# Two attention and feed-forward layers on one core: more filler matmuls, another bank order, another order of the second quantised matmul, and stores by tile

## The edit

The third double bank of the first matmul comes in at hidden tile 6, not 4, and the two last input transposes follow tile 5, not 3. There are 10 filler matmuls ahead of the maximum, not 4, in bank 1. A small product for the scale and three for bias and scale of the second matmul go from VectorE to GpSimd, the mask's conversions come earlier and in four equal parts, and the rounding of one weight is cut into eight parts. In the second matmul TensorE takes block 1's first half ahead of `back(0)`; ScalarE normalises block 0 before it has converted the last six tiles of block 3, and VectorE has another order. The transposes of block 1 of the last layer come in pairs ahead of hidden tiles 6 and 7. The last block is stored tile by tile. The diff, without the new semaphores' names:

```diff
@@
         def hidden_bank(u):
-            return (1, 3, 6)[u % 2 if u < 4 else (u + 1) % 3]
+            return (1, 3, 6)[u % 2 if u < 6 else (u + 2) % 3]
         def tiles(blk, j=0, n=1):
@@
             sp.dma_start(b1e[:], b1_1).then_inc(d_f1, 16)
             sp.dma_start(b2erow[:], row(b2_1)).then_inc(d_f1, 16)
             out_v = out.rearrange("(t p) d -> p t d", p=P)
-            with sp.Fori(0, NBLK) as blk:
+            with sp.Fori(0, NBLK - 1) as blk:
                 sp.wait_ge(f_y, done(f_y, TPB * blk + TPB))
                 sp.dma_start(out_v[:, tiles(blk, 0, TPB), :], x3[:, tiles(blk, 0, TPB), :]).then_inc(stored, 16)
-            sp.wait_ge(stored, 16 * NBLK)
+            for t in range(NT - TPB, NT):
+                sp.wait_ge(f_y, done(f_y, t + 1))
+                sp.dma_start(out_v[:, t:t + 1, :], x3[:, t:t + 1, :]).then_inc(stored, 16)
+            sp.wait_ge(stored, 16 * (NBLK - 1 + TPB))
         @block.tensor
@@
             def first(pair, ms):
                 for m in ms:
                     u = FC * pair + m
-                    if u == 4:
+                    if u == 6:
                         pe.wait_ge(v_ev, 4)
                         pe.wait_ge(q_bo, 1)
                     elif u > 1:
-                        pe.wait_ge(b_h, u - 1 if u < 4 else u - 2)
+                        pe.wait_ge(b_h, u - 1 if u < 6 else u - 2)
                     for h in range(2):
                         if m == 0 and pair == 0:
                             pe.wait_ge(b_xqTv if h else b_xqT, 1)
@@
             input_turn(0)
             input_turn(1)
-            first(0, range(4))
+            first(0, range(6))
             input_turn(2)
             input_turn(3)
-            first(0, range(4, FC))
+            first(0, range(6, FC))
             first(1, range(4))
             def weight_turn(h):
@@
             def warm(n):
                 for _ in range(n):
-                    mm(bank(7, TB), idb[:], w2qT[:, 0:2, :].rearrange("p m d -> p (m d)"), start=True, stop=True)
+                    mm(bank(1, TB), idb[:], w2qT[:, 0:2, :].rearrange("p m d -> p (m d)"), start=True, stop=True)
             pe.wait_ge(w_ev, 3)
             pe.wait_ge(b_h, 14)
-            warm(4)
+            warm(10)
             spread_max(2, 0)
             warm(9)
@@
             second(0, 0)
             second(0, 1)
+            second(1, 0)
             back(0)
-            second(1, 0)
             second(1, 1)
             second(2, 0)
             back(1)
@@
             second(3, 0)
             scores(0, 0, 0)
             second(3, 1)
-            turn(0, 1)
             scores(1, 0, 0)
             back(3)
+            turn(0, 1)
             turn(1, 1)
             scores(2, 0, 0)
             queries(0, 1)
@@
             out_part(0, 1, last)
             out_part(1, 1, last)
             turn3(0, 1)
+            turn3(1, 1)
             hidden(6, 0)
-            turn3(1, 1)
             turn3(2, 1)
+            turn3(3, 1)
             hidden(7, 0)
-            turn3(3, 1)
             for blk in range(1, NBLK - 1):
                 for step, n in ((hidden, 0), (hidden, 1), (hidden, 2), (hidden, 3), (turn3, 0), (turn3, 1), (hidden, 4),
                                 (turn3, 2), (turn3, 3), (hidden, 5), (hidden, 6), (hidden, 7)):
@@
             act.wait_ge(s_hid_ok, 1)
             act.wait_ge(w_T, 3)
-            for blk in range(NBLK):
-                for m in range(FC):
-                    if m % (FC // 2) == 0:
-                        act.wait_ge(c_hq, done(c_hq, 2 * (blk - 2) + 2 * m // FC + 1))
-                    if m not in DVE_INT[blk]:
-                        nc.scalar.activation(hqi[blk % 2][:, m, :], hid[:, m, TB * blk:TB * (blk + 1)], ACT.Copy,
-                                             scale=sc2[:, m:m + 1]).then_inc(c_rn, 1)
-
+            def hidden_int(blk, m):
+
+                if blk > 1:
+                    act.wait_ge(c_hq, done(c_hq, 2 * (blk - 2) + 2 * m // FC + 1))
+                nc.scalar.activation(hqi[blk % 2][:, m, :], hid[:, m, TB * blk:TB * (blk + 1)], ACT.Copy,
+                                     scale=sc2[:, m:m + 1]).then_inc(c_rn, 1)
             def query_copy(g, blk):
@@
                 prepared(1)
                 group_copy(0, blk)
+            for blk in range(NBLK - 1):
+                for m in range(FC):
+                    if m not in DVE_INT[blk]:
+                        hidden_int(blk, m)
+            hidden_int(3, 0)
+            hidden_int(3, 1)
             for j in range(TPB):
                 apply(j, 0)
             for i in range(2):
                 xn_hi(i, 0)
-            for g in range(NQ):
-                query_copy(g, 0)
+            for m in range(2, 6):
+                hidden_int(3, m)
+            query_copy(0, 0)
+            hidden_int(3, 6)
+            query_copy(1, 0)
+            hidden_int(3, 7)
             exp(0, 0)
             exp(1, 0)
             apply(0, 1)
             apply(1, 1)
             exp(2, 0)
             exp(3, 0)
-            xn_hi(0, 1)
             apply(2, 1)
             apply(3, 1)
             exp(4, 0)
             exp(5, 0)
+            xn_hi(0, 1)
             xn_hi(1, 1)
             exp(6, 0)
             exp(7, 0)
@@
             out_copy(1, last)
             relu(5, 0)
             xn3_hi(0, 1)
+            xn3_hi(1, 1)
             relu(6, 0)
-            xn3_hi(1, 1)
             xn3_hi(2, 1)
+            xn3_hi(3, 1)
             relu(7, 0)
-            xn3_hi(3, 1)
             for blk in range(1, NBLK - 1):
                 apply3(blk + 1)
                 for step, n in ((relu, 0), (relu, 1), (relu, 2), (relu, 3), (xn3_hi, 0), (xn3_hi, 1), (relu, 4),
@@
             scaled_probs(7)
             norm_rstd(pool, LN[1], 1)
             pool.wait_ge(w_sc, 2)
-            rounded_weights(w2raw, rw2, range(DC))
+            for c in range(DC):
+                for q in range(4):
+                    w = w2raw[:, c, D * q:D * (q + 1)]
+                    nc.gpsimd.tensor_scalar(w, w, rw2[:, c:c + 1], RN, ALU.mult, ALU.add).then_inc(w_rn, 1)
             norm_rstd(pool, LN[1], 2)
             norm_rstd(pool, LN[1], 3)
+            pool.wait_ge(s_cols, 1)
+            nc.gpsimd.tensor_scalar(s1w[:], sw1[:], sc[:, 2:3], None, ALU.mult).then_inc(w_unit, 1)
             pool.wait_ge(b_xq, 2)
-            pool.wait_ge(w_rn, FC + DC)
+            pool.wait_ge(w_rn, FC + 4 * DC)
             quantised_weights(w2q, w2raw, range(4))
             pool.wait_ge(d_l1, 240)
@@
                     wql[:, k, :].rearrange("p (g f) -> p g f", f=GF), once(wq1_sb, k),
                     wqh[:, k, :].bitcast(F32).rearrange("p (g f) -> p g f", f=GF), ALU.subtract).then_inc(wq_lo, 1)
-            pool.wait_ge(s_in_ok, 1)
+            pool.wait_ge(s_hid_ok, 1)
+            nc.gpsimd.tensor_scalar(s2c[:], sw2[:], sc[:, 4:5], None, ALU.mult).then_inc(c_s2, 1)
+            nc.gpsimd.tensor_scalar(bqc[:], bqc[:], sc[:, 5:6], RN, ALU.mult, ALU.add).then_inc(c_s2, 1)
+            pool.wait_ge(c_s2, 2)
+            nc.gpsimd.tensor_scalar(bqc[:], bqc[:], -RN, None, ALU.add).then_inc(c_s2, 1)
             def biased(blk):
                 pool.wait_ge(q_bo, 1)
@@
                 dve.wait_ge(w_s, i + 1)
                 nc.vector.reciprocal(rw[:], sw[:]).then_inc(w_sc, 1)
-            def masks(k, h, n=1):
-
-                t = slice(B * S // 2 * h, B * S // 2 * (h + n))
+            def masks(k, h):
+
+                t = slice(B * S // 2 * h, B * S // 2 * (h + 1))
                 nc.vector.tensor_scalar(mask[:, k, t], mraw[:, k, t], 0, None, ALU.not_equal).then_inc(m_ok, 1)
             neg_max(0)
@@
                 add(2 * p - 7)
                 neg_max(p)
                 stats1(2 * p - 8)
-                if p > 5:
+                if p in (5, 6):
                     dve.wait_ge(d_mask, 16)
-                    masks(0, p - 6)
+                    masks(0, p - 5)
+                if p == 7:
+                    dve.wait_ge(d_mrest, 16 * HG)
+                    masks(1, 0)
                 sum_inverse(p)
             nc.vector.memset(hmx[:, :, 2], -1.0e38).then_inc(w_bias, 1)
             dve.wait_ge(w_sc, 2)
@@
                 add(t)
                 add(t + 1)
                 stats1(t)
-                if t == 10:
-                    dve.wait_ge(d_mrest, 16 * HG)
-                    masks(1, 0, 2)
+                if t == 8:
+                    masks(1, 1)
             def spread_max(n, at, s):
@@
                 if u == 3:
                     dve.wait_ge(w_q, 8)
                 if u == 6:
-                    dve.wait_ge(m_ok, 3)
+                    dve.wait_ge(m_ok, 4)
                 nc.vector.tensor_scalar(
                     hid[:, m, TB * (2 * pair + h):TB * (2 * pair + h + n)],
                     ps[:, hidden_bank(u) + h:hidden_bank(u) + h + n, :].rearrange("p h t -> p (h t)"), b1i[:, m:m + 1],
@@
             hidden_max(2 * FC - 1, 1, 1)
             dve.wait_ge(b_h, 2 * FC + 1)
```

(27 more changed lines are left out.)

## The program it belongs to

```python
x = x + L0_xattn(layernorm(x), ctx, Wq, Wk, Wv)     # x (2, 1024, 256), ctx (2, 154, 256)
x = x + L0_ffn(layernorm(x), w1, b1, w2, b2)        # hidden width 1024
x = x + L1_xattn(layernorm(x), ctx, ctx, mask, wq, wk, wv, wo, bq, bk, bv, bo)  # 16 heads
x = x + L1_ffn(layernorm(x), w1, b1, w2, b2)        # hidden width 1024

# L0_ffn: activations rounded to 8 bits by one scale over the whole tensor
def quant_act_uint8(x):
    s = maximum(max(x), EPS) / 255.0
    return clip(round(x / s), 0.0, 255.0) * s, s
def quant_linear(x, w, b):
    xq, s_in = quant_act_uint8(x)
    wq, s_w = quant_weight_int8_perchannel(w)       # max |w| of each row / 127
    return einsum('btd,fd->btf', xq, wq) + round(b / (s_in * s_w)) * (s_in * s_w)
L0_ffn = quant_linear(relu(quant_linear(x, w1, b1)), w2, b2)

# L1_xattn: softmax(where(mask == 0, -inf, q k / 4)) v, then wo, bo
# L1_ffn: relu, hidden values and w2 rounded to an 8-bit float, output to a 16-bit one
```

## The kernel as it stood

| | |
|---|---|
| median of 3 runs | 267.71 us |
| the profiled execution's own time, and its span | 267.12 us, 264.2 us |
| PE busy | 240.0 us (91%) |
| DVE busy | 183.8 us (70%) |
| ACT busy | 159.5 us (60%) |
| POOL busy | 72.3 us (27%) |
| L1147 ACT, conversions of hidden values, x25 | 15.5 us |
| L1607 DVE, bias and maximum of hidden tiles, x17 | 19.6 us |
| L412, stores x4, 512 KB each | 2.9 us to landing |

### One profiled run, no edit

The page is one execution under the profiler, slowest core; times in us unless marked ns, Lnnn a source line. Parts: engine busy times, 40 slices in busy tenths (PEclk is TensorE's granted clock), DMA queues, the critical chain, the costliest instruction groups (busy, mean ns, idle before and its releaser), DMA issues.

```text
span 264.2 us, 4613 instructions
## 1 busy us (share of the span) xinstructions
PE 240.0 (91%) x1696; PEld 151.5 (57%) x1701; DVE 183.8 (70%) x345; ACT 159.5 (60%) x263; POOL 72.3 (27%) x105
## 2 busy tenths in 40 slices
PE   5899999678968799969999999999999799999992
PEld 2586776434323356434464366267468678878882
DVE  0679899787997789898879998996932512224053
ACT  1256544697116993886988697798673656352520
POOL 4433788360000022400721910920640110000000
PEclk9999999999995999999999999999999999999999
DMA  7999682000000000000000000000000000201104
GB/s 212 339 387 207 156 286 79 1 2 0 4 0 0 0 0 0 2 0 2 1 2 0 2 0 4 0 2 0 0 2 1 0 0 0 82 0 38 44 0 159
DMA packets 11824, 13.32 MB, mean 50 GB/s; under 512 B 2740, under 2 KB 10804, under 8 KB 11572
## 3 DMA queue, kind: packets, MB, share of 16 engines
q1 hardware_dynamic: 11804, 13.05, 16.3%
HBM read 10.95 MB, written 2.10 MB: 49 GB/s over the span
## 4 chain that ended last, share of the span: by engine, by line
PE 53%; DVE 12%; ACT 10%; POOL 2%; issue 2%; DVEq 0%; POOLq 0%; ACTq 0%
PE ps L886 17%; ACT r L1147 6%; PE ps L761 6%; DVE big L1607 5%; PE ps L971 5%; PE ps L738 5%; PE ps L794 4%; PE ps L825 4%; DVE big L1684 3%; PE ps L806 2%; PE ps L716 2%; ACT big L1096 1%; POOL x_sb L1407 1%; PE ps L750 1%; PE ps L776 1%
## 5 line engine op out<-in xcount | busy, mean ns | idle before, releaser
L1684 DVE SCALAR_TENSOR_TENSOR big<-big,mask 128x1024 f32<-128x1024 f32 x40 | 49.8, 1301 | 1.0 <-ACT big L1198 1.0
L1198 ACT ACTIVATE big<-ps,shift_c 128x1024 f32<-128x1024 f32 x40 | 42.8, 1114 | 6.5 <-PE ps L761 5.1
L1182 ACT ACTIVATE big<-ps,b1e 128x512 fp8e4<-128x512 f32 x32 | 22.0, 688 | 28.9 <-PE ps L886 28.9
L1407 POOL TENSOR_TENSOR x_sb<-x_sb,borow 128x256 f32<-128x256 f32 x16 | 20.5, 1313 | 36.2 <-DVE big L1684 36.2
L886 PE MATMUL ps<-big_r,w1eh 128*128 128x512 f32 x96 | 26.6, 399 | 1.4 <-ACT big L1182 1.4
L331 POOL TENSOR_TENSOR nmean<-st,minus 128x4 f32<-128x4 f32 x12 | 4.5, 371 | 79.3 <-DVE st L318 79.3
L1801 DVE TENSOR_TENSOR big<-ps,big 128x256 f16<-128x256 f32 x16 | 6.8, 424 | 21.1 <-PE ps L971 20.3
L761 PE MATMUL ps<-r,kz 32*128 32x512 f32 x128 | 20.9, 640 | 0.0
L1607 DVE TENSOR_SCALAR_CACHE_REDUCE big<-ps,b1i 128x1024 f32<-128x1024 f32 (+1 forms) x17 | 19.6, 1222 | 1.5 <-PE ps L666 1.4
L886 PEld LDWEIGHTS ps<-big_r,w1eh 128*128 128x128 f32 x96 | 17.5, 188 | 5.2 <-ACT big L1182 1.6
L666 PE MATMUL ps<-r 128*128 128x512 bf16 x62 | 15.8, 381 | 3.0 <-DVE big L1607 2.0
(11 more groups left out here) (190 smaller groups left out, 464.6 us busy)
## 6 DMA issues: line engine op xcount, KB each, us to landing
x_sb<-x SPq DMA_DIRECT2D x4, 512.0 KB, 6.7
big<-w SPq DMA_DIRECT2D x2, 1024.0 KB, 10.0
out<-r SPq DMA_DIRECT2D x4, 512.0 KB, 2.9
big<-maskT SPq DMA_DIRECT2D x1, 1024.0 KB, 11.3
big<-w_1T SPq DMA_DIRECT2D x1, 1024.0 KB, 7.7
w1e_sb<-w_1T SPq DMA_DIRECT2D x1, 1024.0 KB, 7.8
big<-maskT SPq DMA_DIRECT2D x4, 208.0 KB
wq_sb<-wq1T SPq DMA_DIRECT2D x1, 512.0 KB
```

The lines of the kernel that those rows point to most:

```text
L1182: nc.scalar.activation(h8[:, blk % 2, m, :], ps[:, relu_bank(m, blk), :], ACT.Relu, bias=b1e[:, m:m + 1], saturate=False).then_inc(f_h8, 1)
L1198: nc.scalar.activation(es[:, u], ps[:, 2 * (u % 2):2 * (u % 2) + 2, :], ACT.Exp, scale=HD ** -0.5, bias=shift_c[:]).then_inc(t_exp, 1)
L1407: nc.gpsimd.tensor_tensor(x_sb[:, t, :], x_sb[:, t, :], borow[:], ALU.add).then_inc(x_bo, 1)
L1684: nc.vector.scalar_tensor_tensor(out=es[:, u], in0=es[:, u], scalar=CAP, in1=mask[:, 1 if u < 2 else 0, TB * blk:TB * (blk + 1)].unsqueeze ...
```

## A guess before measuring

No single engine was taken to bound the changed part: VectorE, ScalarE and TensorE wait in turn to about 98 us; TensorE is nearly gapless from 126 us. Terms summed to 5.5 us, less some for moved waits: 262.6 us, range 260.3 to 265.6 us.

## Measured

The edit saved 3.1% of the run time.

The changed kernel takes 258.97 us (258.79 to 259.49, 4 runs) against 267.60 us (266.87 to 268.18, 4 runs) of the kernel before: ratio 0.9692, 95% interval 0.9658 to 0.9725. That is 8.6 us faster. The profiled execution took 258.92 us with a span of 256.9 us.

The account below looks back on a forecast made before the run.

Parts of the forecast that it names:

- the scale product: On VectorE's chain: the scale product leaving that chain gives 0.25 us.
- the clock: Before the scale's spread: six more fillers close most of TensorE's gap; second matmul starts about 1.2 us earlier, at full rate.
- the middle: Second matmul and first attention block: clock and new transpose order recover 2.7 us of TensorE's waits.
- three waits of TensorE: TensorE's waits of 1.4, 1.3 and 1.1 us: of 3.8 us recoverable, 2.7 us counted, VectorE being nearly full.
- The front: VectorE just ahead of the last additions: half of the 1.21 us mask conversion comes earlier; 0.6 us counted.
- the wait in the first matmul: Fifth hidden tile's 1.42 us wait goes, but one of about 1.1 us opens before the seventh: 0.3 us gained.
- the stores: End of the kernel: last store is 128 KB, not 512 KB (2.9 us to landing); 0.5 us gained.
- The end: Last layer's second feed-forward block: its 1.36 us wait for the last transposed tile mostly goes; 1.2 us gained.
- The discount for waits that only move: Whole kernel: the 5.5 us sum of terms is reduced by some for waits that only move, giving 262.6 us.
- The feared way to slower: ScalarE stops at block 0's norm for statistics, delaying block 3's six last conversions and the first exponential: 269.0 us; slower, chance 0.05.

Follow-up runs that it names:

- the first four experiments: From the changed kernel, taken back: single last store, 260.92 us; four fillers, 259.26 us; whole order, 262.89 us; whole order and four fillers, 262.19 us.

## Looking back

### Why the forecast had the direction and fell 3.6 us short

**Main cause of what was measured.** The largest single part of the 8.6 us is the new order of the second quantised matmul and the first attention block: with that order taken back (and 4 fillers) the kernel took 262.19 us and not 258.97 us, 3.2 us more. In it ScalarE's place for the norm is the larger half. Taken back alone it cost 1.9 us from the first conversion to the queries of block 0 (19.43 against 17.57 us) and 2.6 us by the medians, 261.58 us. ScalarE converts hidden tiles for 15.4 us without a gap; before the change the norm of block 0, on which all of the attention hangs, stood behind all 25, though the last eight belong to block 3, which TensorE takes up only at 101.9 us in the changed kernel, 9.6 us after the norm; six of them now stand behind it. This needs VectorE's new order too, which scales block 0 ahead of a conversion that waits for ScalarE. It does so 5.8 us after ScalarE's first conversion, in the changed kernel and with ScalarE's order alone taken back, and 7.55 us after it with the whole order taken back. VectorE's order was not taken back by itself, so the 1.9 us are shown as the loss without ScalarE's part, not as its gain alone.

In the profiled executions the lead of 7.3 us comes in this order: 1.0 us ahead of the first bias-and-maximum pass, 1.2 us in the first matmul and the scale product, 0.2 us in the spread of the scale, 2.7 us in the second matmul and the first attention block (1.85 and 0.8 us), 1.15 us in the last layer's transposes and 1.2 us in the last stores, less 0.15 us. The two taken back together, front and last transposes, cost 3.3 us of span. By the medians the parts taken back add up to more than the 8.6 us (3.2, 4.0 and 1.95 us), in part because the time outside the span differs from run to run. The last 1.3 us, from 7.3 to 8.6 us, are not assigned to a part: 0.9 us of them lie outside the span in the profiled pair, and in its 14 other runs the kernel before had a median span of 265.1 us, not the 264.2 us of its profiled execution.

**The step that failed: the clock.** The forecast put 2.7 us on the middle, and said that more fillers keep TensorE's clock up, so that the second matmul starts 1.2 us earlier and runs at full rate. The middle gave 2.9 us: 5.1 us of lead at the queries of block 1, less 2.2 us at the maximum. That the numbers agree is luck. With 4 fillers and not 10 the kernel took 259.26 us, and its profiled span was the same 256.9 us. With the order of before at full clock, the way from the first conversion to the queries of block 0 took 19.38 us; in the kernel before it took 19.41 us, at a granted clock of 0.50 from 80 to 84 us. All that the low clock cost in that execution is 0.2 us, in the spread of the scale: two small products of 0.58 us and not 0.38 us. The step that failed: a half-rate TensorE was charged to the end, though TensorE waited 1.42 us for VectorE right behind it, which waited for ScalarE's conversions. At full rate that wait was 3.21 us: TensorE had slack there, and speed only lengthened the wait. What brought block 0 forward was VectorE's and ScalarE's order. The place decides: in another execution with the order of before, the clock fell right behind that wait, and there it cost 1.15 us (20.53 against 19.38 us for the same way). The forecast also read three waits of TensorE, 3.8 us in all, as what can be recovered. They fell to 1.2 us, but two new ones of 2.7 us opened; the sum of one engine's waits did not measure the gain.

**Where the 3.6 us come from.** Besides the clock, terms were mis-sized: the front by 0.4 us, the wait in the first matmul by 0.65 us, the stores by 0.7 us in the span, and 0.4 us was taken off for nothing. With the middle's 0.2 us, and less 0.15 us that the lead lost on the way, that is the 2.2 us by which the 7.3 us in the span exceed the 5.1 us of the forecast. The rest is the 1.3 us that are not assigned, and 0.1 us of the kernel before itself (267.60 and not 267.71 us).

**The front, 0.6 us forecast, 1.0 to 1.1 us measured.** The forecast took the 1.21 us mask conversion away and gave half of it back for the part that comes earlier, onto a busy VectorE. In the trace that part is right: the part placed at 41.70 us took 0.68 us and turned VectorE's lead of 0.4 us into a lag of 0.24 us. But the part placed at 32.31 us cost nothing, since VectorE stood 0.4 us ahead at 38 us all the same, and a stretched instruction was overlooked: a 128x4 product on VectorE took 1.06 us in the kernel before beside a GpSimd rounding of 128x1024, and 0.43 us with roundings of 128x256. Of that gain a new wait of 0.32 us for TensorE took half. GpSimd's own 128x4 product took 1.23 us beside the mask conversion and 0.19 us with the conversion elsewhere; no wait of VectorE for it shows. The Trainium skill, "GPSIMD Engine Reference", section "Specifications", says that GpSimd's SBUF interfaces are shared with VectorE, with contention for some of VectorE's instruction forms. The trace agrees: each of the two small instructions lasts about as long as the other engine's large one beside it (1.06 us beside 1.11 us, 1.23 us beside 1.21 us), and with the rounding cut into eight parts it is 0.43 us.

**The wait in the first matmul, 0.3 us forecast, 0.95 us measured.** The forecast said that the input transposes would open a new wait of about 1.1 us in place of 1.42 us. It was 0.47 us. The forecast does not show its working. Whole durations from the kernel before overstate it: the 16 transposes take 1.38 us there, with a wait of 0.32 us for ScalarE inside, and a tile's four matmuls 1.04 us to their end. On the chain of waits of the changed kernel they stand at 0.89 us and 0.88 us, right behind one another (62.64 to 64.41 us), and VectorE was busy until 63.96 us.

**The end, forecast well.** The transposes of the last layer's second block were put at 1.2 us; the lead grew by 1.15 us there, and with them and the front taken back the wait of 1.35 us was there again and 1.3 us of lead was lost.

**The stores, 0.5 us forecast, 1.2 to 1.95 us measured.** The forecast guessed a number where the trace had only 2.9 us for 512 KB. With the single store put back the kernel took 260.92 us; from the last VectorE instruction to the end of the span it is 3.5 us with 512 KB and 2.3 us with 128 KB. The 1.2 us agree with the transfers themselves: from issue to landing 2.9 us with 512 KB and 1.8 us with 128 KB. The Trainium skill, "DMA: Bandwidth & Descriptors", section "Anatomy of one DMA — SWDGE (gpsimd) path", gives for transfers issued by GpSimd a fixed cost of about 2.0 us and a part that grows with the bytes; by its rate the 384 KB less would be an estimate of 0.9 us. The stores here are issued by SyncE, and the measured 1.1 us from issue to landing decides.

**The discount for waits that only move.** The terms add up to 5.5 us, 0.4 us was taken off, and hardly anything moved behind the middle: the lead fell by 0.15 us between 113 and 135 us and nowhere else. With TensorE busy for 147.3 of the 152 us behind 104 us, a lead that reaches it stays. The feared way to slower, ScalarE standing still for the statistics of block 0, happened in part: it waited 1.51 us, but no conversion that it held back was needed in that time.

### What to carry to other kernels

Ask of an in-order engine's long list which entry the next stage needs first, and put that one ahead of work whose consumer comes later; here ScalarE stopped for 1.5 us at the norm, and the next stage began 1.9 us earlier. It pays only where the engines ahead deliver early enough, as VectorE's new order did. Before you charge a slow stretch to the end, look at what its engine waits for next: a long enough wait right behind it takes the slow stretch up, while a slow stretch right behind the wait cost 1.15 us here. Do not add up an engine's waits as the gain; compare when the next stage starts. Where the stage behind is saturated, discount nothing from leads that reach it, and size stores by the whole tail from the last instruction, not by a fraction of the landing time.

### What was not expected of the hardware

The mean granted clock of one and the same kernel differs from run to run, and in the profiled executions the dips lie at different places. Seven runs of the kernel before beside the first four experiments had a mean granted clock of 0.980 to 0.998, the changed kernel 0.993 to 0.999, and the one with four fillers 0.986 to 1.000. It matters: of 14 runs of the kernel before, the four with 0.991 or more had spans of 263.5 to 263.9 us, the ten with 0.987 or less 264.9 to 266.5 us (the profiled one, at 0.987, 264.2 us). All 16 runs with ten fillers and TensorE's new order, in four kernels, had 0.991 or more; with four fillers, with the old order or with both, 6 of 12 runs had less. Whether the new order and the fillers together keep dips away was not isolated; with the new order the four fillers cost 0.3 us by the medians. In the kernel with the single store the dip lies in the front, where nothing was edited; with the order taken back it lies behind 88 us (columns: stretch, its length, busy time of PE, PEld, DVE, ACT and POOL, clock, DMA):

```profile
45.00:60.00 15.00, 12.66 (x133) 7.75 (x131) 11.86 (x33) 11.61 (x18) 8.48 (x18) 0.89 0.01 1
```

```profile
84.00:88.00 4.00, 1.33 (x7) 0.39 (x4) 2.51 (x5) 4.00 (x7) 0.00 (x0) 1.00 0.00 0
88.00:104.00 16.00, 15.46 (x86) 10.04 (x96) 12.49 (x20) 11.27 (x20) 2.27 (x5) 0.89 0.00 0
```

In the second, TensorE had worked for 1.33 us of the 4 us before the fall; the same instructions kept the full clock in the execution with the order of before and 4 fillers, after 1.28 us of work in the same 4 us. So one profiled execution with a dip says little about the next. The Trainium skill, "TensorE: Matmul & The Clock Gate", section "What's actually happening", says of the slow start of a kernel that the gate's observation runs free of the kernel's start and that the same kernel therefore differs from run to run. The runs here differ too, in the middle of the kernel; what sets their dips no run here shows.

The time outside the span is not constant either: 2.0 to 2.1 us in the four runs of the changed kernel, 2.0 to 3.1 us in four runs of the one with the front taken back, whose stores are the same. The kernels with a last store of 512 KB had 2.0 to 3.4 us in 18 runs, only one of them under 2.2 us. What sets it stays open, and with it 0.7 us of the 1.95 us that the stores seem to be worth.
